# A transformer-like layer on eight cores: the FFN bias addition on VectorE in place of GpSimd

**Profiler page.** How to read it: one execution, slowest core, us unless ns; L and a number is a source line. 1 busy time by engine, 2 the same in 40 slices (tenths; PEclk the granted TensorE clock), 3 DMA queues, 4 the chain that set the end, 5 groups by cost and what they waited for, 6 DMA issues and landing times.

```text
span 633.1 us, 7035 instructions; the slowest of 8 cores (622.4 to 633.1 us)
## 1 busy us (share of the span) xinstructions
PE 568.9 (90%) x2560; PEld 252.0 (40%) x2560; DVE 328.4 (52%) x284; ACT 281.4 (44%) x236; POOL 142.3 (22%) x189
## 2 busy tenths in 40 slices
PE   1879999999999999999999992789999999997960
PEld 0324444444444444444444441334444444443420
DVE  0324400002777776677777641364665666566861
ACT  3052013235776777777777710423433334342332
POOL 1105020001300000100000000423545444455542
PEclk9979999999999999999999997879999999999975
DMA  8999981002682322232230238653435664334421
GB/s 177 168 301 163 176 128 21 1 1 34 84 133 34 40 44 34 34 49 34 35 44 7 67 68 297 189 166 95 124 60 135 150 160 122 100 84 128 132 88 67
DMA packets 42306, 62.89 MB, mean 99 GB/s; under 512 B 19616, under 2 KB 19616, under 8 KB 42144
## 3 DMA queue, kind: packets, MB, share of 16 engines
q1 hardware_dynamic: 31760, 43.52, 24.2%
q0 software_dynamic: 10368, 18.88, 20.3%
q10 hardware_dynamic: 144, 0.04, 0.1%
HBM read 68.72 MB, written 8.39 MB: 122 GB/s over the span
## 4 chain that ended last, share of the span: by engine, by line
PE 74%; DMA 9%; DVE 6%; ACT 3%; issue 3%; POOL 2%; SPq 2%; DVEq 0%; POOLq 0%; ACTq 0%
PE psB L205 22%; PE psA L205 22%; PE psA L246 11%; PE psB L285 6%; PE psB L302 5%; DMA A<-x 4%; DMA A<-Wffn 4%; PE psA L196 3%; PE psB L196 3%; DVE A L413 2%; POOL A L776 1%; DVE A L433 1%; DMA A<-Wxf 1%; DVE A L405 1%; POOL stat_sb L763 1%
## 5 line engine op out<-in xcount | busy, mean ns | idle before, releaser
L205 PE MATMUL psB<-A 128*128 128x512 bf16 x640 | 141.4, 379 | 0.0
L205 PE MATMUL psA<-A 128*128 128x512 bf16 x640 | 141.4, 379 | 0.0
L246 PE MATMUL psA<-A 128*128 128x512 bf16 x448 | 102.4, 383 | 13.1 <-DVE A L398 13.1
L205 PEld LDWEIGHTS psA<-A 128*128 128x128 bf16 x640 | 62.6, 98 | 75.5
L205 PEld LDWEIGHTS psB<-A 128*128 128x128 bf16 x640 | 62.6, 98 | 75.5
L246 PEld LDWEIGHTS psA<-A 128*128 128x128 bf16 x448 | 44.1, 99 | 67.3 <-issue 15.5
L370 DVE TENSOR_TENSOR A<-A 128x2048 f32<-128x2048 f32 x16 | 36.7, 2293 | 52.1 <-ACT A L532 52.1
L285 PE MATMUL psB<-A 128*128 128x512 bf16 x240 | 57.2, 394 | 6.2 <-DVE A L405 3.8
L302 PE MATMUL psB<-A 128*128 128x512 bf16 x240 | 57.0, 393 | 5.4 <-DMA A<-A 5.4
L542 ACT ACTIVATE A<-A,dvec_sb 128x512 bf16<-128x512 f32 x32 | 22.6, 719 | 82.6 <-DVE A L398 82.5
L365 DVE TENSOR_SCALAR A<-A,dvec_sb 128x2048 f32<-128x2048 f32 x16 | 20.6, 1286 | 73.0 <-ACT A L527 72.8
(11 more groups left out here) (63 smaller groups left out, 520.2 us busy)
## 6 DMA issues: line engine op xcount, KB each, us to landing
A<-x SPq DMA_DIRECT2D x16, 512.0 KB, 11.2
A<-x SPq DMA_DIRECT2D x32, 256.0 KB, 3.6
A<-xn SPq DMA_DIRECT2D x16, 512.0 KB, 4.7
out<-A SPq DMA_DIRECT2D x16, 512.0 KB, 5.0
A<-Wffn SPq DMA_DIRECT2D x8, 512.0 KB, 9.2
A<-Wxf POOLq DMA_DIRECT2D x8, 256.0 KB, 7.9
A<-Wxb POOLq DMA_DIRECT2D x8, 256.0 KB, 11.2
A<-Wgxf POOLq DMA_DIRECT2D x8, 256.0 KB, 3.8
```

The costliest lines, as they stand in the source:

```text
L205: last = e.matmul(ps[:, t * 512:(t + 1) * 512], wt[:, k * 128:(k + 1) * 128], mv[:, k * 2048 + t * 512: k * 2048 + (t + 1) * 512], start=k ...
L246: mm = e.matmul(ps, a4[:, c:c + 128], hv[:, k * 2048 + t * 512: k * 2048 + (t + 1) * 512], start=d == 0 and k == 0, stop=d == 1 and k == C ...
```

**Old kernel.**

- time, median of 3 runs: 635.37 us (635.29 to 637.94)
- profiled execution: its time: 634.78 us
- its span (slowest core, number 6; others from 622.4): 633.1 us
- TensorE busy: 568.9 us, 90%
- VectorE busy: 328.4 us, 52%
- ScalarE busy: 281.4 us, 44%
- GpSimd busy: 142.3 us, 22%
- share of TensorE in the chain that ended last: 74%

**Reference program.**

```python
def _rglru(x, a_logit, Wx, bx, Wgx, bgx, Wga, bga, Wo, bo, reverse):
    x = x @ Wx + bx
    a = sigmoid(x @ Wga + bga) * sigmoid(a_logit)
    xin = sqrt(1.0 - a * a) * (sigmoid(x @ Wgx + bgx) * x)
    return _linear_scan(a, xin, reverse) @ Wo + bo
# attn(x)
xg = gelu(x)
y = (_rglru(xg, fwd..., False) + _rglru(xg, bwd..., True)) / 2 + x
attn = gelu(y) @ ld_W + ld_b + x
# ffn(x)
w = (weights >= 0.0) * 2.0 - 1.0
ffn = clip((x @ w.T) * scale + bias, -100.0, 100.0)
# layer
x = layernorm(x + attn(x))
x = layernorm(x + ffn(x))
```

**Patch.** The addition of the row `fbi` to the scaled FFN product leaves GpSimd's queue (`bias_row`, 16 times) and stands at the head of `r2` in VectorE's, ahead of the clip, in the same buffer and with the same semaphores. GpSimd's other operations keep their order.

```diff
         def r2(i):
 
+            e.wait_ge(s_sc, i + 1)
+            e.tensor_add(f_ap[i % 4], f_ap[i % 4], fbi).then_inc(s_fb, 1)
             e.wait_ge(s_fb, i + 1)
             e.tensor_scalar(f_ap[i % 4], f_ap[i % 4], 100.0, -100.0,
                             ALU.min, ALU.max).then_inc(s_cl, 1)
...
-        def bias_row(i):
-            e.wait_ge(s_sc, i + 1)
-            e.tensor_tensor(f_ap[i % 4], f_ap[i % 4], fbi, ALU.add).then_inc(s_fb, 1)
-
...
         rstd1(0)
         rstd1(1)
-        bias_row(0)
         rstd2(0)
...
         for i in range(8):
             rstd2(2 + i)
             rstd1(4 + i)
             xa_row(6 + i)
-            bias_row(3 + i)
...
         rstd2(13)
-        bias_row(14)
         rstd2(14)
-        bias_row(15)
         rstd2(15)
```

More of the change, by code:

```diff
@@ L786, in pool_program @@
         xa_row(4)
-        bias_row(1)
         rstd2(1)
@@ L790, in pool_program @@
         xa_row(5)
-        bias_row(2)
         for i in range(8):
@@ L801, in pool_program @@
         xa_row(14)
-        bias_row(11)
         rstd1(13)
@@ L806, in pool_program @@
         rstd1(14)
-        bias_row(12)
         rstd2(12)
         rstd1(15)
-        bias_row(13)
         rstd2(13)
-        bias_row(14)
         rstd2(14)
-        bias_row(15)
         rstd2(15)
```

**Outcome.** The edit saved 0.95% of the run time.

The changed kernel takes 630.88 us (median of 5 runs, 629.93 to 631.87) against 635.52 us for the kernel before in the same comparison: a ratio of 0.9905, 95% interval 0.9886 to 0.9924. The ratio is taken over fast runs alone: one of the five of the kernel before took 681.72 us, in a slower state in which the cores of a die show a lower granted clock. The two medians by themselves give 0.993; the change makes the kernel faster by 0.7 to 1%.

The account below looks back on a forecast made before the run. TensorE was taken to set the pace through most of the loop, and rows passing between engines its end from 566 us. Four terms there, together 6.4 us, taken as 6, gave 629.4 us, range 626.2 to 632.8.

Parts of the forecast that it names:

- The middle of the loop is neutral: Row loop, 480 to 566 us: one more VectorE addition per row, some 11 us against 33 idle, none reaching TensorE.
- The rival it named: VectorE's in-order queue: additions delay TensorE's bank-freeing results 1.25 us in twelve rows, 15 us lost, about 644 us; slower 0.04.
- Two engines hinder each other at x1: End of loop: x1 is long beside GpSimd's bias addition; without it row 14's falls from 2.79 to about 0.85 us.
- 0.7 us (row 14, with the new addition behind x1): x1 of row 14: 1.95 us gained, 1.25 given back for the new addition before the next r1.
- 1.85 (row 15): x1 of row 15: freed of the GpSimd addition beside it, nothing new ahead of it, 1.85 us gained.
- The shorter way to the last clip: Between last scaling and its clip: VectorE's 3.86 us idle becomes an addition of 1.25, 2.6 us gained.
- Row 10's clip: Clip of row 10: an addition of about 1.25 us replaces a 2.59 us wait for GpSimd, 1.3 us gained.
- the four terms: End of loop: clip of row 10, x1 of rows 14 and 15, last scaling to clip; together 6.4 us, taken as 6.

**Why the prediction was right.**

The prediction was 629.4 us by 6 us of gain, all of it at the end of the loop; measured were 630.88 us after 635.52, and a gain of 5.0 us in the stretch from the first FFN matmul to the start of the last normalization. (The terms below: VectorE makes a row's first residual sum, r1, and its normalization, x1; later it scales the row's FFN product and clips it to plus or minus 100, and the bias addition stands between these two. Rows are numbered 0 to 15.) The main cause: **at the end of the loop GpSimd's bias addition no longer stands between VectorE's scaling and clip, nor blocks x1.** x1 of rows 14 and 15 fell from 2.79 and 2.68 us to 0.81 each, and the way from the last scaling to its clip from 5.08 to 2.66. Moving only the last four rows shortened the stretch from 198.7 to 194.2 us, of 193.7 with the whole change; moving only the first twelve left it at 199.0: there TensorE sets the pace, and another GpSimd addition (for the input rows) keeps x1 of rows 2 to 13 at 2.7 us.

**The middle of the loop is neutral: right.** The prediction gave VectorE some 11 us more between 480 and 566 us and expected TensorE to see none of it. VectorE worked 61.55 us there after 52.66, and TensorE was busy for all 86 us both times. The size was too high: only six additions of 1.22 us, 7.3 us, fall into the stretch. The rival it named, that the additions delay the results by which VectorE empties TensorE's banks and cost 15 us, did not happen.

**Two engines hinder each other at x1: right, and the size too.** It was read from rows that x1 takes 2.7 us beside a GpSimd addition and 0.81 alone. With the change x1 of rows 14 and 15 took 0.81 us each. With two GpSimd additions of 1.89 us put beside them again x1 took 2.23 us, ended 0.55 us after the GpSimd operation both times, and 3.2 of the 5.0 us were lost. The Trainium skill (SBUF — State Buffer, section "SBUF: two separate sides") states that VectorE and GpSimd share one pair of ports as an exclusive lock when the VectorE operation is in a two-port mode or has two inputs in SBUF, and that whichever starts first holds the pair for its whole instruction while the other waits. The trace agrees: x1 started 0.2 us after the GpSimd operation, and of the 0.81 us that it takes alone 0.55 lay behind that operation's end; in which mode x1 ran no run here shows. As predicted the terms were 0.7 us (row 14, with the new addition behind x1) and 1.85 (row 15): counted from the first FFN matmul r1 of row 15 started 0.7 us earlier, and the last FFN matmuls 2.6 earlier.

**The shorter way to the last clip: right at the clip, partly lost behind it.** Predicted were 2.6 us won, by an addition of 1.25 in place of a wait of 3.86 for GpSimd; between the last scaling and its clip 5.08 us became 2.66, a gain of 2.4. But the squares of row 15 then had to wait on ScalarE, whose queue has the normalization of row 14 first, so that from the last scaling to the last normalization only 1.5 us were left (10.5 to 9.0). With these two operations swapped it took 8.1 us. This term should have been followed past the clip. GpSimd's statistics of row 14, ahead of that normalization, were slower too, beside VectorE's clip and residual sum of row 15: two of their three operations took 1.01 and 0.90 us in place of 0.55 and 0.19. No run shows what that alone cost.

**Row 10's clip: the term that failed.** The prediction counted 1.3 us for row 10's clip: its wait of 2.59 us for GpSimd, less an addition of 1.25. The addition of row 9, now ahead of r1 of row 11 in VectorE's queue, made x1 of row 11 start about 0.9 us later in the stretch, so r1 of row 12 came only 0.4 us earlier; row 11's own addition took the rest, and r1 of row 14 started at the same point as before (162.5 us into the stretch in both). With rows 0 to 9 left on GpSimd r1 of row 12 came 1.2 us earlier than before, and 0.8 us of it lasted to the end on the cores whose last matmuls took no longer.

**What the sum did not see.** It put the four terms in a row, as if they lay on one chain. Before the change two ways ended together at the last scaling: x1 of row 15, transpose and the last FFN matmuls (ended at 616.56), and the rows 13 and 14 passing through VectorE, ScalarE and GpSimd, with clips 7.5 us apart (scaling at 616.74). The stretch was 198.6 to 198.8 us on all cores, though these matmuls took anything from 5.8 to 6.4 us: where they were done early, the other way held the end back. The prediction counted nothing for row 14, whose clip waited 3.88 us for GpSimd. With x1 relieved but the additions of rows 14 and 15 left on GpSimd the last FFN matmuls started 2.5 us earlier (181.7 to 179.2 us into the stretch), and the stretch gained only 0.7 us (198.0). With all additions on VectorE but x1 of the last two rows hindered it gained 1.8 (196.9), and that is a little too much, since x1 took 2.23 us there and not the 2.7 to 2.8 of the kernel before. Both together gained 5.0, since the change moves both: the clips of the last rows come 5.0 and 5.1 us apart.

**One more term was luck.** The last FFN matmuls took 5.30 us after 6.34 on the slowest core of each kernel, about 1 us that was not predicted. It counts because after the change the last scaling had little else to wait for (VectorE was free 0.1 us after they ended): on the one core where they took 5.85 us the stretch was 194.2 and not 193.7. The granted clock was 0.59 from 610 to 617 us before and 0.76 from 607 to 614 after, means between the lower level (1.2 GHz) and the higher (2.4 GHz); TensorE had idled 5.44 us ahead of them before and 4.27 after. With rows 10 to 15 on VectorE they took 5.99 us behind 4.30 us of idling on the slowest core, so the idle time alone does not set it, and what does stays open.

By the way of x1 and the last matmuls the account of the profiled cores is: nothing up to r1 of row 14, 0.7 and 1.85 us from the two x1, 1.0 from the matmuls, 2.4 at the clip, 0.9 given back on ScalarE: 5.05 us, and 5.1 measured there (198.8 to 193.7). The total came near 6 in part because the matmuls gave 1.0 that nobody counted, while row 10's 1.3 and 0.9 of the last clip's gain did not arrive.

**What to carry to other kernels.**

When a loop runs out, look for the rows that pass from engine to engine and follow every way that meets at the last of them; a relief of one way is worth nothing beyond the point where the other ends. An elementwise operation on GpSimd had two prices here: its own time and its place in a queue behind other work, and the time of the VectorE operation that it blocked. In the middle of the loop, where TensorE was busy without a gap, an extra VectorE operation was free, but its place in the queue still mattered for the first rows of the end.

**What the runs showed of the hardware.**

VectorE hinders GpSimd as well. The statistics of row 13, operations on 128x1 elements, after the change beside VectorE's addition, clip and residual sum, all with their inputs in SBUF:

```profile
609.54 1.23 DVE L429 TENSOR_TENSOR A<-A 128x1024 f32<-128x1024 f32 x1
609.69 1.13 POOL L762 TENSOR_SCALAR stat_sb<-stat_sb 128x1 f32<-128x1 f32 x1 [6.08 <-ACT A L556]
...
611.74 1.23 DVE L435 SCALAR_TENSOR_TENSOR A<-A 128x1024 f32<-128x1024 f32 x1 [0.17 <-DVE A L431]
612.12 0.90 POOL L774 TENSOR_TENSOR stat_sb<-stat_sb 128x1 f32<-128x1 f32 x1
```

They take 1.13 and 0.90 us and end 0.05 us after VectorE's operation (at 610.82 and 610.77, at 613.02 and 612.97). With VectorE idle, at the end of the same trace, they take 0.19 us each:

```profile
620.75 0.19 POOL L762 TENSOR_SCALAR stat_sb<-stat_sb 128x1 f32<-128x1 f32 x1 [2.62 <-ACT A L556]
621.09 0.55 POOL L765 TENSOR_TENSOR stat_sb<-stat_sb,mhalf_sb 128x1 f32<-128x1 f32 x1
621.78 0.19 POOL L774 TENSOR_TENSOR stat_sb<-stat_sb 128x1 f32<-128x1 f32 x1
```

A VectorE operation with one of its two inputs in PSUM was not hindered. In the kernel before, r1 of row 13 lies wholly within a GpSimd addition and takes its usual 1.21 us; the addition's own 2.80 us, against 2.34 at the median, began while x1 of row 12 still ran (to 583.41):

```profile
582.82 2.80 POOL L776 TENSOR_TENSOR A<-A 128x1024 f32<-128x1024 f32 x1
583.33 1.21 DVE L405 SCALAR_TENSOR_TENSOR A<-A,psB 128x1024 f32<-128x1024 f32 x1
```
